# Attention passes: expert outputs behind chunk 6 on TensorE, shares and output copy behind the maxima on VectorE

**Profile.** One profiled execution on the slowest core, in us unless ns is written; L12 is line 12 of the kernel. 1 busy time (PEld: TensorE's weight loads), 2 busy tenths in 40 slices (PEclk: granted clock), 3 DMA queues, 4 the chain that ended last, 5 costly groups with the idle time before them and its releaser, 6 DMA issues. The chain is left out here.

```text
span 2786.4 us, 37406 instructions
## 1 busy us (share of the span) xinstructions
PE 2542.0 (91%) x13454; PEld 1490.8 (54%) x13454; DVE 2333.8 (84%) x2899; ACT 2011.2 (72%) x3253; POOL 2013.2 (72%) x682
## 2 busy tenths in 40 slices
PE   7897899999976799999999999999999999999988
PEld 3454344443443465656656566565655656556565
DVE  7685777777733899898998989989899898998996
ACT  4222466666643798897988979889798897988974
POOL 0656011111211999999999999999999999999996
PEclk9898999999978799999999999999999999999999
DMA  6337999888541231321313213132131321313210
GB/s 188 116 116 179 260 218 236 205 200 224 211 161 49 105 130 29 117 92 46 130 26 119 92 46 130 25 120 92 46 130 24 121 92 46 130 24 114 92 46 8
DMA packets 121586, 316.00 MB, mean 113 GB/s; under 512 B 15517, under 2 KB 76445, under 8 KB 104878
## 3 DMA queue, kind: packets, MB, share of 16 engines
q1 hardware_dynamic: 91210, 233.32, 27.3%
q0 software_dynamic: 27888, 79.24, 10.3%
q10 hardware_dynamic: 2304, 1.05, 0.2%
HBM read 278.89 MB, written 43.13 MB: 116 GB/s over the span
## 5 line engine op out<-in xcount | busy, mean ns | idle before, releaser
L1523 DVE TENSOR_TENSOR_SCAN l_st<-l_p_a,l_hl,l_st 128x512 f32<-128x512 f32 x768 | 930.2, 1263 | 90.5 <-ACT l_p_a L1808 83.3
L1721 POOL TENSOR_TENSOR l_st<-l_st,lw_cs 128x2048 f32<-128x2048 f32 x192 | 878.4, 4634 | 3.2 <-ACT l_hl L1813 3.2
L1808 ACT ACTIVATE l_p_a<-l_dt,lw_a_neg 128x512 f32<-128x512 f32 x1024 | 666.5, 681 | 67.2 <-DVE keep_xg L1523 41.1
L1713 POOL TENSOR_TENSOR l_st<-l_bs,l_dtu 128x2048 f32<-128x2048 f32 (+1 forms) x128 | 555.1, 4337 | 57.2 <-PE l_p_y L2098 53.3
L2098 PEld LDWEIGHTS l_p_y<-keep_ident,l_st 128*128 128x128 f32 x3072 | 355.1, 145 | 118.6 <-issue 73.0
L2098 PE MATMUL l_p_y<-keep_ident,l_st 128*128 128x128 f32 x3072 | 380.5, 281 | 28.7 <-POOL l_st L1721 28.7
L1020 ACT ACTIVATE a_pr<-a_p_s 128x512 f32<-128x512 f32 x512 | 284.7, 596 | 143.8 <-PE a_p_s L1089 140.0
L931 DVE TENSOR_REDUCE a_mpart<-a_p_m 128x1 f32<-128x512 f32 x512 | 312.0, 679 | 12.2 <-PE a_p_m L1045 11.0
L1523 DVE TENSOR_TENSOR_SCAN keep_xg<-l_p_a,l_hl,keep_xg 128x512 f32<-128x512 f32 x256 | 314.5, 1265 | 1.6
L1721 POOL TENSOR_TENSOR keep_xg<-keep_xg,lw_cs 128x2048 f32<-128x2048 f32 x64 | 299.7, 4682 | 2.0 <-ACT l_hl L1813 2.0
L858 POOL DMA_DIRECT2D a_w<-in_w_dram x32 | 23.1, 737 | 327.2 <-PE a_p_m L1119 271.3
(11 more groups left out here) (246 smaller groups left out, 4007.9 us busy)
## 6 DMA issues: line engine op xcount, KB each, us to landing
l_bs<-s_bc SPq DMA_DIRECT2D x64, 1024.0 KB, 4.7
lw_cs<-s_bc SPq DMA_DIRECT2D x64, 1024.0 KB, 4.7
a_w<-in_w_dram POOLq DMA_DIRECT2D x32, 1024.0 KB, 12.0
late<-in_w_dram POOLq DMA_DIRECT2D x32, 1024.0 KB, 19.4
kx<-s_kp SPq DMA_DIRECT2D x96, 256.0 KB, 12.3
s_kp<-late SPq DMA_DIRECT2D x96, 128.0 KB, 2.1
s_vp<-late SPq DMA_DIRECT2D x16, 544.0 KB, 3.5
a_vg<-s_vp SPq DMA_DIRECT2D x16, 544.0 KB, 14.8
```

Source lines behind the costliest of these rows:

```text
L1523: eng.tensor_tensor_scan(st[k % NG][:, n, :], p_a[:, n, :], st[k % NG][:, n, :], hl[:, k, n:n + 1], ALU.mult, ALU.add).then_inc(scan_ok, 1)
L1713: eng.tensor_tensor(st[n][:, first:NG, :], bs[:, 4 * n + first:4 * n + 4, :], dtu[(k // NG) % 2][:, :].unsqueeze(1).broadcast_to([P, NG - ...
L1721: eng.tensor_tensor(st[n][:, :, :], st[n][:, :, :], cs[:, 4 * n:4 * n + 4, :], ALU.mult).then_inc(cm_ok, 1)
L1808: eng.activation(p_a[:, n, :], dt[c % 2][:, :], ACT.Exp, scale=a_neg[:, c, m:m + 1]).then_inc(dA_ok, 1)
```

**Old kernel.**

- median of the runs: 2783.31 us (2783.25 to 2787.44)
- profiled execution: 2788.2 us, span 2786.4 us
- TensorE matmul busy: 2542.0 us (91%)
- VectorE busy: 2333.8 us (84%)
- ScalarE busy: 2011.2 us (72%)
- GpSimd busy: 2013.2 us (72%)
- mean granted TensorE clock: 0.966 of full speed
- maxima (L931), first to last start: 273.7 to 759.3 us

**Reference program.**

```
attn = einsum('bhqd,bhkd->bhqk', query, key) / scale      # 16 heads of width 16, 2048 keys
attn = softmax(attn); out = einsum('bhqk,bhkd->bhqd', attn, value)
...
flat_idx = top-8 rows of each expert; merged = einsum('bked,bke->bed', tok, vals)
h = gelu([merged, 1] @ w1)          # 32 experts, 257 -> 1024
o = [h, 1] @ w2                     # 1025 -> 256
out = zeros.at[flat_idx].add(o * vals)
```

**Change tried.** On TensorE, `outputs` of a set moves from chunk 1 of the even pass to chunk 6, behind the values of chunk 5. On VectorE, the copy `experts_out` moves from the ninth maximum to behind all maxima, and `one_choice` from behind the bias add to ahead of the wait for the turned rows (`hTp_ok`).

```diff
@@ maxima (VectorE)
                         if i == 0:
                             wait(eng, neg_ok, g - 1)
-                        if i == 8 and hg % 2 == 0 and g > 2:
-                            experts_out(g // 2 - 2)
@@ step (VectorE)
                     maxima(g, b, hg)
+                    if hg % 2 == 0 and g > 2:
+                        experts_out(g // 2 - 2)
+                    if g == HG:
+                        eng.wait_ge(consts, 16 * 4)
+                    if g >= HG:
+                        one_choice(g - HG, b - 1, hg)
                     if hg % 2:
                         eng.wait_ge(hTp_ok, q + 1)
...
                     if g == 0:
                         return
-                    if g == HG:
-                        eng.wait_ge(consts, 16 * 4)
-                    if g >= HG:
-                        one_choice(g - HG, b - 1, hg)
                     take(*prev(g, b, hg))
@@ weigh (TensorE)
-                            if c == 1 and hh == 1 and hg % 2 and 1 < g < G - 1:
-                                outputs(b * QB + hg // 2 - 1)
                         if c:
                             values(c - 1)
+                        if c == 6 and hg % 2 and 1 < g < G - 1:
+                            outputs(b * QB + hg // 2 - 1)
                         if c == 6 and following and following[2] % 2:
                             hidden(*following)
```

**Effect.** The edit cost 0.94% of the run time.

| | before | after |
|---|---|---|
| median of the runs | 2784.86 us (2783.25 to 2787.44, 4 runs) | 2810.34 us (2809.14 to 2815.12, 4 runs) |
| ratio, 95% interval | | 1.0094 (1.0076 to 1.0111) |
| profiled execution | 2788.2, span 2786.4 us | 2809.5, span 2807.6 us |
| mean granted TensorE clock | 0.966 | 0.962 |

The kernel became slower by 0.94%. Between the bias add of pass 3 and the last attention copy the stage took 414.6 us before (391.1 to 805.7) and 436.4 us after (391.8 to 828.2): 21.8 us more, where the whole span has 21.2 us more. So all of it lies in this stage. The medians differ by 4 us more than these two traces.

What follows compares the result with a forecast made beforehand. TensorE was taken to bound the attention stage together with ScalarE's exponentials. Heads and tails 6, store 10 and seventh weights 4 made 20 us over 2783.3, about 2803 us, range 2783 to 2820.

Steps and rivals of the forecast that it cites:

- the store's part: Odd passes: ScalarE's copy of hidden rows waits for the late store of expert outputs, 2 us in each of five, +10.
- The head gets 3.2 us shorter in five passes and 0.9 in the first: Even pass's head: maxima start about 3 us earlier, seventh score group at 584.7 not 588.0; 3.2 us less, first pass 0.9.
- TensorE gains little from the shares' move alone: Even pass's head: shares moved into VectorE's idle time bring TensorE little, as the gelu and its table loads stand in the way.
- The outputs cost 3.84 us in the tail: Even pass's tail: 3.64 us of outputs uncovered, perhaps 0.2 waiting on VectorE's copy; with the head, +6 in six passes.
- TensorE waits 4 us for the seventh set's weights: Before the seventh outputs, about 20 us after the sixth: weight transfers take 20.3 us, issued over 3.5; some 4 us wait.

**Why the prediction was right in its sum and wrong in its parts.**

The forecast was 2803 us, in a range of 2783 to 2820, and slower with a chance of 0.7; 2810.34 us were measured, 25.5 us (0.9%) more than before. The direction and the store's part were foreseen; that the sum came out as close as it did was luck, as errors of opposite sign cancelled.

The main cause of the measured outcome is the move of the expert outputs on TensorE out of the time in which ScalarE computes the gelu. With that move alone the kernel took 2809.45 us; with the shares' move alone it took 2771.27 us, against 2786.52 for the kernel before beside them. So a gain of 15 us was swallowed by a loss of 39 us (2810.34 less 2771.27). That loss has three parts, told apart by what mended them, read from six pairs of passes (an even and the following odd one) in the timelines. A head is the stretch from the bias add to the last step of the maxima, a tail from there to the copy of the attention result, an odd pass the rest:

- *The outputs' own time, 16.9 us.* TensorE's 3.64 us of outputs lengthen each tail by 3.5 us; at their old place they cost 0.75 us (heads of 24.2 us with them, of 23.45 without them at the full clock). The kernel with both other parts mended still needs this much more by the traces (13.8 us by the medians) than the one with the shares alone.
- *A lower clock behind the gelu gap and behind late hidden rows.* Without the outputs TensorE waits 2.7 us for ScalarE in the head, the granted clock averages 0.57 of full speed in the next 4 us (its two levels are 2.4 and 1.2 GHz), and the value matmuls take 1.91 us, not 1.06. Filling the gap with useless matmuls kept the clock at 1.00 in five of six heads and took the kernel to 2792.32 us.
- *The store behind 4 MB of weights.* Both are released by the outputs, which now end 30.6 us behind the bias add where they ended 10.4 us behind it; the store lands 24.5 us after its issue (median), and ScalarE's next write to the buffer, the hidden rows, waits. With a buffer of its own for the outputs the kernel took 2796.83 us; with the store issued ahead of the weights it landed in 1.6 us and the kernel took 2802.18 us.

Filling and buffer together take 22.3 us off the six pairs (403.3 to 381.0), and the kernel then took 2785.02 us. Each alone takes 16.3 and 14.6 us off, 30.9 in sum: the two overlap, since the clock also fell behind two of the waits for the store and the filling also shortened these waits, so neither has a price of its own.

ScalarE's part of the gap is two table loads of 1.28 us around a gelu of 0.31 us. The Trainium skill, page "ScalarE: Activation LUTs", section "What ACT_TABLE_LOAD costs", gives 1283 ns for such a load; the trace agrees. On the clock the Trainium skill, page "TensorE: Matmul & The Clock Gate", section "Part 1: The HAM clock gate", states that activity of the array releases a gate that otherwise passes half of the pulses. The traces agree: the granted clock was 1.00 with the gap filled and 0.57 behind the gap left open.

Step by step:

- *The head gets 3.2 us shorter in five passes and 0.9 in the first.* Wrong, and the step that failed most. Five heads became 8.3 us shorter in sum, not 16, and the first 1.7 us longer. The start behind the gelu was read rightly, but matmuls were taken at their usual durations while the clock had fallen; with the gap filled and the late store mended each of these heads took 23.45 us, 3.1 us under the common 26.53.
- *TensorE gains little from the shares' move alone.* Wrong where the outputs stay in place: there the kernel took 2771.27 us, 15 us less, since the wait for the maxima stands in front of the outputs, not beside the gelu, and in two passes it also cost clock (outputs of 4.97 us instead of 3.64).
- *The outputs cost 3.84 us in the tail.* Right: 3.5 us in each of six.
- *The store makes ScalarE wait, 2 us in each of five odd passes, 10 in all.* The mechanism was right. Its direct part measured 6.8 us, 0.4 to 2.0 a pass; TensorE at half clock behind two of these waits, which was not foreseen, added 2.8. The odd passes grew by 9.9 us.
- *TensorE waits 4 us for the seventh set's weights.* It did not: each transfer took 11.6 us to land there (median, at most 14.5), not the 20.3 of the stretch from which the price was taken, and no key loads run in that part. The gap between the sixth and seventh outputs was 19.3 us, and the last weights landed at 775.2 at the latest, 1.6 us before the seventh outputs start. With the weights issued 3 us later, behind the store, TensorE did sit idle for 1.0 us before the seventh outputs.
- *Not in the sum:* the stretch behind the last bias add became 2.6 us shorter. That is not the shares' move: with the shares put back it was as short (33.17 us). The granted clock was 0.85 there against 0.76 before, behind the same 3.14 us wait for the gelu in both; why it was low for a shorter time stays open, and it is no gain of the change.

So 20 us were forecast and 21.8 read in this stage of the traces: the head's shortfall of about 10 us was made up by the weights' missing 4 us and the last stretch's 2.6 us, and by tails priced 1.9 us too high in sum.

**What to carry to other kernels.**

Before moving a block of work on a saturated engine, ask what wait it covers now: a gap of another engine that it hid is opened again, and the engine's clock may fall behind it. Then follow every transfer that the block releases to the next writer of its buffer; here a store of 4 KB behind 4 MB of loads in one queue took 24.5 us. And time the parts of a combined change one by one: here one half was worth 0.5% and the other hid it.

**What the runs showed of the hardware.**

- Behind one wait of TensorE of 2.7 us the granted clock averaged 0.57 over the next 4 us; in one of six such heads of the changed kernel with a buffer of its own for the outputs it stayed at 1.00. A wait of 1.66 us, with sparse matmuls behind it, was followed by outputs at the lower clock in two passes of the kernel before and not in others.
- 24 matmuls of 256 columns that nobody reads, 2.78 us in all, made the changed kernel faster by 18 us.
- Behind a wait of 3.14 us in the last pass the granted clock averaged 0.76, 0.80, 0.85 or 0.95 over the rest of the stage from trace to trace, and the stretch took from 35.8 down to 31.9 us.
- A store of 4 KB landed in 1.6 us in front of 4 MB of loads, with the DMA engines all but idle, and in 24.5 us behind them.
